# Softmax denominators of a cross attention: inverted and applied batch by batch with DMA and GpSimd inside the attention stage, where TensorE and VectorE applied them in the stage behind it

### What is the reference?

```python
def reference(x, ctx_512, ...):
    # x: 32 x 64 x 128, ctx_512: 32 x 1601 x 64
    x = x + _L0_xattn_ref(_layernorm(x, axis=-1), ctx_512, ...)   # self attention, then cross attention on ctx_512
    x = x + _L0_attn_ref(_layernorm(x, axis=-1), ...)             # two causal linear attentions
    x = x + _L0_ffn_ref(_layernorm(x, axis=-1), ...)              # one shared and eight routed experts
    return x

# inside _L0_xattn_ref, with 16 heads, D = 32, y = ee = ctx_512 in the cross attention:
def _mha(x, y, ...):
    xn = _ln(x, lnx_g, lnx_b)
    yn = _ln(y, lny_g, lny_b)
    q = jnp.einsum('bsc,hcd->bhsd', xn, wq)
    k = jnp.einsum('btc,hcd->bhtd', yn, wk)
    v = jnp.einsum('btc,hcd->bhtd', yn, wv)
    a = jax.nn.softmax(jnp.einsum('bhsd,bhtd->bhst', q, k) * D ** (-0.5), axis=-1)
    ...
    o = jnp.einsum('bhst,bhtd->bhsd', a, v)
    o = o.transpose(0, 2, 1, 3).reshape(x.shape[0], x.shape[1], H * D)
    x_out = x + o @ li1_w + li1_b
    h = jax.nn.gelu(_ln(x_out, ln3_g, ln3_b) @ li2_w + li2_b, approximate=False)
    return x_out + h @ li3_w + li3_b
```

### Which lines change?

An object `Inverse` takes the place of the `inv` steps. While batch x is being attended, SP fetches the denominators of batch x-1 from `attended` into 128 partitions (`fetch`, ahead of the context load and behind a wait for that batch's sums), DVE takes reciprocals at step 3 (`invert`), SP writes them to DRAM and reads them back spread over 64 partitions a half (`hand_out`), and POOL multiplies (`scale`). The last batch is done in `finish_tokens`. `proj` and `keep` move from among the `sum` steps to the second norm, into another PSUM bank, the opening does them ahead of the weight turns `t1` and `t2`, and the residual has three buffers instead of two. Expert steps (`up`, `down`) move up into the places left among the `sum` steps.

```diff
@@ -134,7 +133,7 @@
             with ExitStack() as inner:
                 latent_self_attention(nc, a, w, ps, lambda n, s, d=F32: sb("self_" + n, s, d, inner))
         w["attended"] = sb("attended", [P, B, 512])
-        w["den"] = sb("den", [P, 2, B * 512 // P])
+        w["inverse"] = Inverse(nc, w, lambda n, s: sb("inverse_" + n, s), lambda n: whole.enter_context(nc.semaphore("i_" + n)))
         with ExitStack() as inner:
             cross_attention(nc, a, w, ps, lambda n, s, d=F32: sb("cross_" + n, s, d, inner))
         with ExitStack() as inner:
...
-def denominators(w, half, b0, b1):
-
-    row = w["attended"][CY * half:CY * half + 1, b0:b1, :].rearrange("p b n -> p (b n)")
-    return row, w["den"][:, half, b0 * 512 // P:b1 * 512 // P]
+class Inverse:
+
+
+    def __init__(self, nc, w, sb, sem):
+        self.nc, self.w = nc, w
+        flat = w["keys"][:, :, :, :, :].rearrange("p q b r t -> p (q b r t)")
+        self.spread = flat[:, 8 * TJ * CY + HS:8 * TJ * CY + HS + 512]
+        self.den = sb("den", [P, 2, 512 // P])
+        self.out = nc.dram_tensor("inverse_rows", (B, 2, 512), F32, kind="Internal").ap()
+        self.den_in, self.den_inv, self.inv_in, self.spread_in, self.scaled = (
+            sem("den_in"), sem("den_inv"), sem("inv_in"), sem("spread_in"), sem("scaled"))
+
+    def row(self, x, half):
+        return self.w["attended"][CY * half:CY * half + 1, x, :]
+
+    def fetch(self, sp, x):
+
+        if x:
+            sp.wait_ge(self.inv_in, 32 * x)
+        for half in range(2):
+            sp.dma_start(self.den[:, half, :], self.row(x, half)).then_inc(self.den_in, 16)
+
+    def invert(self, dve, x):
+
+        dve.wait_ge(self.den_in, 32 * x + 32)
+        self.nc.vector.reciprocal(self.den[:, :, :], self.den[:, :, :]).then_inc(self.den_inv, 1)
+
+    def hand_out(self, sp, x):
+
+        sp.wait_ge(self.den_inv, x + 1)
+        for half in range(2):
+            sp.dma_start(self.out[x, half, :].rearrange("(p c) -> p c", p=P), self.den[:, half, :]).then_inc(self.inv_in, 16)
+        sp.wait_ge(self.inv_in, 32 * x + 32)
+        if x:
+            sp.wait_ge(self.scaled, x)
+        for half in range(2):
+            sp.dma_start(self.spread[CY * half:CY * half + CY, :], self.out[x, half, :].partition_broadcast(CY)).then_inc(self.spread_in, 16)
+
+    def scale(self, pool, x):
+
+        pool.wait_ge(self.spread_in, 32 * x + 32)
+        att = self.w["attended"][:, x, :]
+        pool.tensor_tensor(att, att, self.spread, ALU.mult).then_inc(self.scaled, 1)
 
 
...
+                        if g or i:
+                            sp.wait_ge(sum_out, g * HB + i + 1)
+                            inverse.fetch(sp, g * HB + i - 1)
                         if not (last and i >= HB - 2):
                             context.load(sp, g * HB + (i + 2), slot_of(i + 2))
+                        if g or i:
+                            inverse.hand_out(sp, g * HB + i - 1)
+                        if not (last and i >= HB - 2):
                             if i % 2 == 0:
                                 place_queries(g * (HB // 2) + i // 2, slot_of(i + 2))
                         if not (last and i == HB - 1):
                             place_max(g * HB + (i + 1), slot_of(i + 1))
 
-                for g in range(0, PASSES - 1):
-                    one_pass(g, False)
-
-                sp.wait_ge(sum_out, EARLY + 1)
-                for half in range(2):
-                    row, place = denominators(w, half, 0, EARLY)
-                    sp.dma_start(place, row).then_inc(den_in, 16)
-                one_pass(PASSES - 1, True)
-                sp.wait_ge(den_inv, 1)
-                for half in range(2):
-                    row, place = denominators(w, half, 0, EARLY)
-                    sp.dma_start(row, place).then_inc(inv_in, 16)
-                sp.wait_ge(inv_in, 32)
+                for g in range(PASSES):
+                    one_pass(g, g == PASSES - 1)
 
             @block.gpsimd
             def _(pool):
                 context.split(pool, 1, 1)
 
                 def one_pass(g, last):
-                    for i in range(HB if not last else HB - 2):
-
-                        pool.wait_ge(summed, (g * HB + i) * TJ + HELD)
-                        context.normalise(pool, g * HB + (i + 2), slot_of(i + 2))
-                        context.split(pool, g * HB + (i + 2), slot_of(i + 2))
+                    for i in range(HB):
+
+                        if not (last and i >= HB - 2):
+                            pool.wait_ge(summed, (g * HB + i) * TJ + HELD)
+                            context.normalise(pool, g * HB + (i + 2), slot_of(i + 2))
+                            context.split(pool, g * HB + (i + 2), slot_of(i + 2))
+                        if g or i:
+                            inverse.scale(pool, g * HB + i - 1)
                         if isinstance(g, int) and g == 0:
                             ternaries(i)
...
@@ -1181,6 +1214,8 @@
                         for j, (early, late) in enumerate(schedule(i, last)):
                             for item in early:
                                 handle(ring, item, x, i)
+                            if j == 3 and x:
+                                inverse.invert(dve, x - 1)
                             if ahead2 and j == 2:
                                 context.means(dve, x + 2, slot_of(i + 2))
                             if ahead2 and j == 6:
...
+        spare = flat[:, 0:6 * 512].rearrange("p (b n) -> p b n", b=6)
+        rest = flat[:, 6 * 512:]
         x0 = sb("x0", [P, GT, C])
         added = sb("added", [P, GT, C])
...
-        hid = flat[:, GB * 512:GB * 512 + FT * GN].rearrange("p (f n) -> p f n", f=FT)
-        qkvz = flat[:, GB * 512 + FT * GN:].rearrange("p (i k c) -> p i k c", i=GT, k=4)
+        hid = rest[:, 0:FT * GN].rearrange("p (f n) -> p f n", f=FT)
+        qkvz = rest[:, FT * GN:FT * GN + GT * 4 * C].rearrange("p (i k c) -> p i k c", i=GT, k=4)
+        xo_third = rest[:, FT * GN + GT * 4 * C:FT * GN + GT * 5 * C].rearrange("p (i c) -> p i c", i=GT)
         q2 = sb("q2", [P, GT, C])
         q2b = sb("q2b", [P, GT, C])
...
         T2 = [("t2", q, q + 3) for q in range(5)]
-        OPENING = [t for pair in zip(several("inv", GB), T1 + T2) for t in pair] + several("proj", GT) + [("keep",)]
+        OPENING = several("proj", GT) + [("keep",)] + T1 + T2
         late = lambda e: [("late", e)]
-        BODY = [("moments", 0)] + several("inv", 0, 2) + late(6) + [("apply", 0)] + late(7) + [("turn", 0), ("logits",)] + several("hid", FT) + late(8) + [("mlp",)]
-        BODY += [("moments", 1)] + several("inv", 2, 5) + [("apply", 1)] + several("inv", 5, 6) + [("turn", 1), ("next",)] + several("inv", 6, GB)
+        BODY = [("moments", 0)] + late(6) + [("apply", 0)] + late(7) + [("turn", 0), ("logits",)] + several("hid", FT) + late(8) + [("mlp",)]
+        BODY += [("moments", 1)] + several("proj", GT) + [("apply", 1), ("keep",), ("turn", 1), ("next",)]
         BODY += several("qkvz", GT) + up(0, 1) + [("prev",)] + up(2, 3)
-        BODY += halves(0, 1) + up(4, 5) + halves(1, 2) + up(6, 7) + halves(2, 3) + down(0) + halves(3, 4) + up(8, 9) + halves(4, 5) + [("proj", 0)]
-        BODY += halves(5, 6) + [("proj", 1)] + halves(6, 7) + [("proj", 2)] + halves(7, 8) + [("y",), ("proj", 3)] + down(1) + [("keep",), ("turn", 2)]
-        BODY += up(10, 11) + [("lin",), ("moments", 2)] + down(2) + up(12, 13) + [("apply", 2)] + down(3) + up(14, 15) + down(4) + up(16, 17)
+        BODY += halves(0, 1) + up(4, 5) + halves(1, 2) + up(6, 7) + halves(2, 3) + down(0) + halves(3, 4) + up(8, 9) + halves(4, 5) + down(1)
+        BODY += halves(5, 6) + up(10, 11) + halves(6, 7) + down(2) + halves(7, 8) + [("y",)] + up(12, 13) + [("turn", 2)]
+        BODY += down(3) + [("lin",), ("moments", 2)] + up(14, 15) + down(4) + [("apply", 2)] + up(16, 17)
         BODY += [("turn", 3), ("low",)] + down(5)
         TAIL = late(6) + late(7) + [("logits",)] + late(8) + up(0, 1, 2, 3)
         TAIL += [s for e in range(NX) for s in down(e) + up(*range(2 * e + 4, min(2 * e + 6, 2 * NX)))]
         EXPERTS = ("up", "down", "logits")
-        AHEAD = ("inv", "proj", "keep")
+        AHEAD = ("proj", "keep")
 
         def program():
...
@@ -1546,6 +1575,8 @@
                 pool.wait_ge(both_ready, 1)
 
                 for kind, x, y, arg in program():
+                    if kind == "hid" and x == 0 and arg[0] == 0:
+                        inverse.scale(pool, B - 1)
                     if kind == "moments":
                         norms.on_pool(pool, x, arg[0], w["minus_half"])
                         if arg[0] == 0:
...
                         n = arg[0] if arg else None
-                        xo = xo2[:, (y if kind in EXPERTS else x) % 2, :, :]
-                        if kind == "inv":
-                            dve.wait_ge(inv_spread, x * GB + (n + 1))
-                            att = w["attended"][:, x * GB + n, :]
```

(59 more changed lines are left out.)

### What did one profiled run look like?

How to read it: one execution, slowest core, us unless ns; L and a number is a source line. 1 busy time by engine, 2 the same in 40 slices (tenths; PEclk the granted TensorE clock), 3 DMA queues, 4 the chain that set the end, 5 groups by cost and what they waited for, 6 DMA issues and landing times. The chain is left out here.

```text
span 1665.8 us, 26056 instructions
## 1 busy us (share of the span) xinstructions
PE 1464.1 (88%) x10425; PEld 708.0 (42%) x10425; DVE 1084.5 (65%) x2100; ACT 723.9 (43%) x868; POOL 522.6 (31%) x419
## 2 busy tenths in 40 slices
PE   4678786379899999999999999999999877889788
PEld 3345454223333333333333333333433434464647
DVE  8767875676865766656666575666654365767574
ACT  1445442125455455555555555545555211232334
POOL 5112213422553343423434233342430031303130
PEclk9989897689999999999999999999999997999899
DMA  7000000210110110110111011011100000000000
GB/s 124 1 1 1 0 0 21 57 36 21 36 37 21 36 37 21 37 46 22 26 46 37 21 36 38 19 36 46 34 16 3 15 0 7 1 14 1 7 1 14
DMA packets 53379, 40.44 MB, mean 24 GB/s; under 512 B 21128, under 2 KB 48400, under 8 KB 53264
## 3 DMA queue, kind: packets, MB, share of 16 engines
q1 hardware_dynamic: 51376, 38.83, 9.7%
q10 hardware_dynamic: 1888, 0.01, 0.1%
HBM read 21.65 MB, written 1.05 MB: 14 GB/s over the span
## 5 line engine op out<-in xcount | busy, mean ns | idle before, releaser
L1272 ACT ACTIVATE cross_expd<-banks 128x1024 f32<-128x1024 f32 x384 | 387.0, 1024 | 432.0 <-PE banks L1367 430.4
L1384 PE MATMUL banks<-cross_expd,keys 128*64 128x512 f32 (+1 forms) x1664 | 399.5, 603 | 6.8 <-ACT cross_expd L1272 1.0
L1367 PE MATMUL banks<-cross_q_hi,cross_ctx_T 64*128 64x512 f16 x1536 | 301.3, 379 | 5.9 <-DMA cross_q_hi<-cross_max_rows 5.5
L1132 DVE TENSOR_REDUCE cross_part_max<-banks 128x1 f32<-128x512 f32 x256 | 175.8, 687 | 196.4 <-PE banks L1330 195.8
L1367 PE MATMUL banks<-cross_q_lo,cross_ctx_T 64*128 64x512 f16 x1536 | 300.0, 377 | 0.0
L1384 PEld LDWEIGHTS banks<-cross_expd,keys 128*64 128x64 f32 (+1 forms) x1664 | 106.7, 136 | 184.9 <-issue 150.1
L884 POOL TENSOR_TENSOR keys<-keys,context_mean 128x832 f32<-128x832 f32 x32 | 50.6, 1582 | 398.5 <-DVE context_mean L912 398.5
L1133 DVE TENSOR_REDUCE cross_part_max<-banks 128x1 f32<-128x512 f32 x256 | 174.3, 681 | 0.0
L1330 PE MATMUL banks<-cross_ctx_T,cross_q_hi 64*128 64x512 f16 (+1 forms) x1024 | 153.5, 332 | 16.5 <-DVE cross_part_max L1132 6.4
L1137 DVE TENSOR_REDUCE cross_part_max<-banks 128x2 f32<-128x512 f32 x128 | 88.5, 691 | 69.4 <-PE banks L1330 66.8
L888 POOL TENSOR_TENSOR context_rstd<-context_var,minus_half 128x13 f32<-128x13 f32 x32 | 77.7, 2428 | 176.7 <-DVE context_var L918 176.7
(11 more groups left out here) (251 smaller groups left out, 2179.0 us busy)
## 6 DMA issues: line engine op xcount, KB each, us to landing
keys<-in_ctx SPq DMA_DIRECT2D x32, 384.0 KB
cross_q_hi<-keys SPq DMA_DIRECT2D x60, 128.0 KB, 2.4
cross_q_lo<-keys SPq DMA_DIRECT2D x60, 128.0 KB, 2.4
prep_x<-in_x SPq DMA_DIRECT2D x4, 256.0 KB, 4.3
li_a<-in_L_xattn_a_li_w SPq DMA_DIRECT2D x4, 256.0 KB, 4.3
attended<-in_L_ffn_expert_w SPq DMA_DIRECT2D x1, 1024.0 KB, 8.3
cross_q_hi<-cross_max_rows SPq DMA_DIRECT2D x64, 2.0 KB
fin_x<-in_x SPq DMA_DIRECT2D x4, 256.0 KB, 3.0
```

Of the source, the lines that this page charges most:

```text
L1132: nc.vector.tensor_reduce(part_max[:, k, 0:1], bank, AX.X, ALU.max).then_inc(ring_done, 1)
L1272: act.activation(expd[:, e:e + 2, 512 * (j % 2):512 * (j % 2) + 512], two, ACT.Exp, scale=SCORE_SCALE / QUERY_SCALE).then_inc(exp_done, 1)
L1367: last = nc.tensor.matmul(ps[:, SCORE + 2 * k + r, :], ctx_T[rows, slot_of(i), at:at + P], q[rows, slot_of(i), 512 * half:512 * half + 512 ...
L1384: last = nc.tensor.matmul(ps[CY * half:CY * half + CY, SUM, :], ctx_n[0:m, slot_of(i), j, :], expd[0:m, k, 512 * half:512 * half + 512], s ...
```

### What were the times without the change?

| | before |
|---|---|
| time, median of 3 runs (lowest to highest) | 1668.34 us (1667.85 to 1670.63) |
| profiled execution, its own time | 1667.56 us |
| profiled execution, span from first to last instruction | 1665.8 us |
| PE busy | 1464.1 us (88%) |
| DVE busy | 1084.5 us (65%) |
| ACT busy | 723.9 us (43%) |
| POOL busy | 522.6 us (31%) |
| mean granted TensorE clock | 0.954 |

### What did the forecast say?

PE, and DVE behind it in the first group, was taken to bound the finish stage, and PE cross attention. From 1668.3 us, less 24 in the finish plus 6 in cross attention, it forecast 1650 us, range 1637 to 1668.

### Did it help?

Run time went down by 1.2%.

The changed kernel takes 1646.99 us (median of 4, 1645.95 to 1655.47) against 1668.09 us: ratio 0.9881, 95% interval 0.9847 to 0.9915. The profiled executions have spans of 1645.4 and 1665.8 us.

The account below looks back on a forecast made before the run.

Parts of the forecast that it names:

- 24 us gained in the finish stage: Finish stage: work taken off the PE chain, and DVE behind it in the first group, saves about 24 us.
- 6 us lost in cross attention: Cross attention: a small stall in some batches and a short reciprocal in each add about 6 us together.
- Opening: Start of the finish stage: projection begins about 8 us earlier without eight spreads and multiplies; 1 us given back to weight turns.
- Sums: Sum steps of three groups: moving four projections out frees up to 7.9 us a group, about 5 kept, 15 us together.
- Second norm: Second norm of the groups: moved projections fill the gap the spreads leave, at no gain there.
- shorter waits: Finish stage: another 1 to 2 us gained from shorter waits.
- the named danger: SP's order in cross attention: context load issued 4.2 us later, landing by 1016.7 while DVE wants it at 1016.47.
- The rival: Cross attention: late load stops DVE about 1 us in 30 batches, PE waits too, costing 30 us; 1674 us, slower (chance 0.17).

### Why was the prediction right, and which terms were mis-sized?

The prediction was 1650 us, as 24 us gained in the finish stage and 6 us lost in cross attention; 1646.99 us was measured. Direction and main mechanisms held. The sizes were 31.7 us gained in the finish and 10.2 us lost in cross attention, so two errors of 8 and 4 us partly cancelled, and that the total came within 3 us is in part luck; 1.1 us lies in stages ahead of both.

**The main cause of the faster time is the projection's move out of the sum steps.** With the projection put back among the sums, and the expert steps in their old order with it, the kernel took 1667.6 us, 0.9987 of the kernel before (0.9972 to 1.0001), although the spreads by TensorE and the multiplies by VectorE were still gone. With the expert order alone put back it took 1651.99 us, so 15.6 us hang on the projection's place. In the traces the first three groups, which do the next group's projection, shrank by 25.3 us (235.6 to 210.3 us): to rounding 20.4 us by the projection's place, 2.1 us by the expert order, and 2.9 us were left for the spreads and multiplies that are gone. No run moved the projection and kept the spreads in the second norm, so what the move gives without that room is not shown. With the projection among the sums TensorE paced them: one projection (1.9 us) and a pair of sums (1.9 us) repeat every 3.8 us, while VectorE without them runs the step in 2.58 us.

**Opening: right in size, but what was given back was something else.** I forecast about 7 us: the projection starts about 8 us earlier because it no longer waits for eight spreads and multiplies, and 1 us goes back to the weight turns behind it. It is 7.0 us (30.2 to 23.2 us). The projection starts 8.7 us earlier, but takes 8.62 us at a granted clock of 0.83 instead of 7.21 us at 1.00. The turns cost nothing that shows: TensorE is done with them and stands idle for 2.77 us until VectorE's first norm is ready.

**Sums: the size was off.** I kept 5 us of the 7.9 us that four projections take in each group, since VectorE and the experts would bind. The first group gave 3.1 us: it has no expert work, so VectorE takes over. The second and third gave 8.3 us each, the whole 7.6 us of four projections and a little more: TensorE was busy 56.2 of the second group's 60.6 us and still paced it. Moving expert steps into the freed places mattered little: with their old order the kernel took 0.9887 of before instead of 0.9881, and the two groups changed by 1.2 and 0.2 us. Work that TensorE does earlier there it need not do later.

**Second norm: no gain was forecast, beyond 1 to 2 us in all for shorter waits; 1.5 to 2.6 us a group was measured.** The projection fills idle time of TensorE there. In the kernel with the projection back among the sums TensorE was busy 2.58 of 7.0 us in the first group's second norm, the granted clock was 0.72, and the next eight matmuls took 5.22 us instead of 3.88 us. The projection's cost in place is therefore only 1.4 us a group or less, not its 7.2 us.

**Cross attention: the named danger was real, and larger.** The prediction named the late context load as a small stall of about 6 us together with the reciprocals. With the load alone put ahead of the fetch again, 7.8 of the 10.2 us came back and the kernel took 1641.65 us. Every second batch, the odd ones, became longer, by up to 1.05 us; in the odd batch read at 990 us VectorE wants the context 4.28 us behind the copy of the sums, and waits 0.33 us for it; the reciprocal (0.19 us), the multiply (1.26 us) and the extra transfers cost nothing that shows once the load and, in one batch, the multiply were moved. The forecast had the data land 0.2 us behind VectorE's need, but it was worked out from an even batch, where VectorE wants the data 5.0 us behind the copy of the sums; there no wait came, because the load went out 0.3 us sooner than forecast. That 0.2 us lies near the 0.33 us waited in an odd batch is chance.

**Not seen: 3.1 us in one batch.** In batch 2 GpSimd's new multiply stands ahead of the subtraction for the ternary weights. VectorE's comparison beside it, with two inputs in SBUF, ended 0.8 us behind that subtraction in every case, so it ended later. TensorE waited 4.1 us instead of 2.8 us, its granted clock was 0.61 behind that, and twelve matmuls took 4.16 us instead of 2.80 us. With the early load and the multiply behind the ternary weights as well, batch 2 was back from 40.4 to 37.7 us and all of cross attention's loss was gone (919.2 us from the first copy of sums to the last, against 919.9 us before the change). The Trainium skill, page "SBUF — State Buffer", section "SBUF: two separate sides", says that a VectorE instruction with two SBUF inputs and a GpSimd instruction that reads SBUF exclude each other for the whole instruction; the trace agrees, with 4.38 and 3.17 us beside the subtraction for the same comparison that took 0.95 us at its shortest.

The rival, 1674 us by a stall of 1 us in each of 30 batches, did not come: the even batches had slack, and the odd ones were 0.5 us longer in the mean than their usual 28.41 us.

### What carries over to other kernels?

Ask of each step which engine paces it before you take work out: four projections of 1.9 us taken out gave 8.3 us in the groups that TensorE paced, and 3.1 us where VectorE took over. When a queue serves in order, a new wait belongs behind the issues that were already early: the same transfers, with a wait for the sums, cost 7.8 us ahead of the load and nothing that shows behind it. Putting needed work into a gap can cost less than its length if the engine would else come out of the gap at a lower clock.

### What did the runs show of the hardware?

After short gaps TensorE's granted clock fell and stayed low into the next work. After 4.1 us of idling in batch 2 of the changed kernel it was 0.61 over the next 6.1 us, a mean between the two levels of 1.2 and 2.4 GHz; it was 1.00 after 2.8 us of idling in the kernel with the multiply behind the ternary weights. After the second norm without a projection it was 0.72 in the first group, with it 1.00. It is not the same every time: the fourth group has no projection there in any of the six kernels, and the eight matmuls behind that norm took 3.85 to 5.49 us.

Four normalisations of 128 x 128 on VectorE took 1.11 us alone, 2.05 us beside one GpSimd multiply or addition, and 3.01 us in the new opening, where two of 1.26 us each follow one another. TensorE stood idle 2.77 us for them in the new opening. So an estimate, 3.01 less 2.05 us, is that 1.0 us of the opening's gain went back to the last batch's multiply by its inverses, which GpSimd does there.
